# Gated recurrence with logarithm and exponential on ScalarE, larger expert tiles, loads issued a stage earlier, other orders

**Profile.** The page is one execution under the profiler, slowest core; times in us unless marked ns, Lnnn a source line. Parts: engine busy times, 40 slices in busy tenths (PEclk is TensorE's granted clock), DMA queues, the critical chain, the costliest instruction groups (busy, mean ns, idle before and its releaser), DMA issues. The chain is left out here.

```text
span 2898.8 us, 46615 instructions
## 1 busy us (share of the span) xinstructions
PE 2404.2 (83%) x15636; PEld 1764.5 (61%) x15636; DVE 1769.0 (61%) x4318; ACT 1326.8 (46%) x3308; POOL 836.8 (29%) x777
## 2 busy tenths in 40 slices
PE   4777699999995899698999999778687878647774
PEld 3555456666664677467898999645455555425553
DVE  6666688888885888540000000065689999957884
ACT  1222167777774445342222222133456666535663
POOL 1000056666663444430000000170111212114553
PEclk9999899999998999799999999889899999968996
DMA  3000010100102301611121211340100000010001
GB/s 75 1 0 0 25 35 28 33 29 29 33 24 84 128 32 40 175 68 35 61 68 61 67 61 61 77 132 24 28 22 15 22 15 14 6 36 19 19 16 51
DMA packets 135221, 126.87 MB, mean 44 GB/s; under 512 B 44720, under 2 KB 126455, under 8 KB 134184
## 3 DMA queue, kind: packets, MB, share of 16 engines
q1 hardware_dynamic: 120936, 104.02, 12.1%
q0 software_dynamic: 5760, 12.87, 1.5%
q10 hardware_dynamic: 8384, 8.24, 0.9%
HBM read 82.30 MB, written 40.95 MB: 43 GB/s over the span
## 5 line engine op out<-in xcount | busy, mean ns | idle before, releaser
L1949 DVE COPY ex_y<-ex_ps_y 112x512 f32<-112x512 f32 x40 | 27.7, 691 | 519.2 <-PE ex_ps_y L1916 519.2
L1916 PE MATMUL ex_ps_y<-moe_w,ex_hT 128*112 128x256 f32 x1280 | 282.9, 379 | 0.0
L1938 ACT ACTIVATE ex_hT<-ex_ps_h 128x448 f32<-128x448 f32 x160 | 86.9, 543 | 408.0 <-PE ex_ps_h L1906 408.0
L876 ACT ACTIVATE ca_es<-ca_scores,ca_nm 125x112 f32<-125x112 f32 x1024 | 257.3, 402 | 27.6 <-DVE ca_nm L735 27.5
L1906 PE MATMUL ex_ps_h<-ex_xT,moe_w 128*128 128x224 f32 x1280 | 251.0, 355 | 1.1 <-ACT ex_xT L1930 1.1
L1916 PEld LDWEIGHTS ex_ps_y<-moe_w,ex_hT 128*112 128x112 f32 x1280 | 223.7, 177 | 46.4
L1906 PEld LDWEIGHTS ex_ps_h<-ex_xT,moe_w 128*128 128x128 f32 x1280 | 244.0, 192 | 4.4 <-ACT ex_xT L1930 1.5
L1980 POOL DMA_INDIRECT co_rows<-expert_out,moe_batch_slots x64 | 63.8, 997 | 622.0 <-issue 622.0
L735 DVE TENSOR_REDUCE ca_nm<-ca_scores 125x8 f32<-125x896 f32 x192 | 198.9, 1075 | 45.5 <-PE ca_scores L824 45.5
L937 POOL TENSOR_TENSOR ca_folded<-ca_es 125x896 f32<-125x896 f32 x96 | 200.2, 2085 | 72.1 <-ACT ca_es L876 65.1
L824 PE MATMUL ca_scores<-ca_qm,ca_kT 64*125 64x448 f32 x768 | 179.8, 572 | 5.5 <-ACT ca_es L876 3.0
(11 more groups left out here) (472 smaller groups left out, 5795.7 us busy)
## 6 DMA issues: line engine op xcount, KB each, us to landing
moe_w<-L_ffn_moe_w SPq DMA_DIRECT2D x16, 1024.0 KB, 16.5
ca_ct<-ctx SPq DMA_DIRECT2D x32, 375.0 KB
expert_in<-ma_zeros SPq DMA_DIRECT2D x7, 1280.0 KB
ex_xr<-expert_in SPq DMA_DIRECT2D x40, 224.0 KB, 2.7
expert_out<-ex_y SPq DMA_DIRECT2D x40, 224.0 KB, 2.4
ck_ct<-ctx ACTq DMA_DIRECT2D x16, 375.0 KB
ck_ct<-ctx SPq DMA_DIRECT2D x16, 375.0 KB
lc_cx<-context_by_head SPq DMA_DIRECT2D x64, 64.0 KB
```

Source lines behind the costliest of these rows:

```text
L876: last = nc.scalar.activation(es[:, t, a * S:(a + 1) * S], ps_s[0:TN, 2 * i + h // 4, h % 4 * S:(h % 4 + 1) * S], ACT.Exp, bias=nm[:, t, a ...
L1916: last = nc.tensor.matmul(ps_y[p % 2][0:S, b * D:(b + 1) * D], hT[:, p % 2, f, b * S:(b + 1) * S], w2s[:, p // PER, f], start=f == 0, stop ...
L1938: nc.scalar.activation(hT[:, p % 2, 2 * h:2 * h + 2].rearrange("p f n -> p (f n)"), ps_h[h][:, 0:2 * R2], ACT.Gelu).then_inc(g_done[h], 1)
```

**Timings so far.**

| | us |
|---|---|
| median of 3 runs | 2903.91 (2903.59 to 2906.33) |
| profiled execution | 2900.65, span 2898.8 |
| TensorE busy | 2404.2 (83%) |
| VectorE busy | 1769.0 (61%) |
| ScalarE busy | 1326.8 (46%) |
| GpSimd busy | 836.8 (29%) |
| second product of the experts, TensorE | 282.9 |
| recurrence, a scan over 448 columns, VectorE | 1.09 |
| recurrence, a normalising operation, VectorE | 0.45 |
| recurrence, two table loads of ScalarE a pair | 1.28 each |
| TensorE's first waits for loads: combine, cross-attention, dispatch | 16.4, 15.0, 11.5 |

**Task.**

```python
# layer 0: linear attention, softmax cross-attention with the context, then
#   causal self-attention and a mixture of 8 experts (top 2, capacity 1120 each):
act = gelu(einsum('ech,ehf->ecf', exp_in, moe_w1))
exp_out = einsum('ecf,efh->ech', act, moe_w2)
# layer 1: gated recurrence (per token: decay a, gate i, value v from ternary weights)
#   a = sigmoid(...), signal = sqrt(max(1 - a*a, 1e-8)) * sigmoid(i) * v
log_dc = log(clip(dc, 1e-10, None))            # in chunks of 64 tokens
cum_decay = exp(cumsum(log_dc, axis=2))
weighted = vc / clip(cum_decay, 1e-10, None)
intra = cum_decay * cumsum(weighted, axis=2)
chunk_states = intra_c + cd_c * state[:, None, :]
#   then a gated feed-forward with 8-bit rounded activations
# layer 1: linear cross-attention with the context, and a last 8-bit projection
```

**Modification.** In the recurrence the normalised rows come from ScalarE (a scale and a shift per row); the eight scans of the decay become one scan over the concatenated chunks; the inverse of the cumulated decay is exp(-ln(.)), and the square root exp(0.5 ln(.)), both on ScalarE; the carry into the second chunk is one product and one sum; the orders of the steps on all engines differ. Experts take three tiles of up to 384 rows (3 x 128; the last of an expert 352). Weights and first rows of cross-attention and of the context stream are loaded in the stage ahead. In the combine the sums stand behind the context stream's steps. In linear attention the output product goes to another PSUM bank.

```diff
-                    last = nc.vector.scalar_tensor_tensor(x, ps_v[0:S, b * D:(b + 1) * D], rr[:, b:b + 1],
+                    last = nc.vector.scalar_tensor_tensor(x, ps_t[0:S, b * D:(b + 1) * D], rr[:, b:b + 1],
...
+                if later(k):
+                    pe.wait_ge(x2_done[p], k)
...
-                if not (isinstance(k, int) and item(k, p) == 0):
-                    pe.wait_ge(x2_done[1 - p], k + p)
+                after(k, p, pe, vb_done)
...
+                pe.wait_ge(xnT_done, item(k, p) + 1)
                 for b in range(2):
                     for i in range(DC):
-                        last = nc.tensor.matmul(ps_v[0:S, b * D:(b + 1) * D], gT[:, i, b * S:(b + 1) * S],
+                        last = nc.tensor.matmul(ps_t[0:S, b * D:(b + 1) * D], gT[:, i, b * S:(b + 1) * S],
...
+class CrossLoads:
+
+
+
+    def __init__(self, nc, own, ctx, w):
+        sb = lambda n, s, d=FP32: own.enter_context(nc.sbuf_tensor("ca_" + n, s, d))
+        sem = own.enter_context(semaphores(nc, "ca_in_"))
+        self.ctx, self.w = ctx, w
+        self.wt = {m: sb("w" + m, [P, DC, D]) for m in "qkvo"}
+        self.bias = {m: sb("b" + m, [P, DC]) for m in "qk"}
+        self.bv = sb("bv", [TN, D])
+        self.bo = sb("bo", [S, D])
+        self.ct = sb("ct", [TN, 2, TC, D])
+        self.weights, self.ready = sem("weights_loaded"), [sem(f"c_ready{i}") for i in range(2)]
+
+    def rows(self, sp, b, p):
+        sp.dma_start(self.ct[:, p], self.ctx[b].rearrange("(c t) n -> t c n", c=TC)).then_inc(self.ready[p], 16)
+
+    def load(self, sp):
+
+        w, loaded = self.w, self.weights
+        for m in "qkvo":
+            sp.dma_start(self.wt[m][:], w["W" + m].rearrange("(c p) n -> p c n", p=P)).then_inc(loaded, 16)
+        for m in "qk":
+            sp.dma_start(self.bias[m][:], w["b" + m].rearrange("(c p) -> p c", p=P), allow_slow_non_contiguous=True).then_inc(loaded, 16)
+        sp.dma_start(self.bv[:], w["bv"].rearrange("(a n) -> a n", a=1).to_broadcast([TN, D])).then_inc(loaded, 16)
+        sp.dma_start(self.bo[:], w["bo"].rearrange("(a n) -> a n", a=1).to_broadcast([S, D])).then_inc(loaded, 16)
+        for p in range(2):
+            self.rows(sp, p, p)
...
+            side.load(sp)
+            side.fetch_first(sp)
...
+    def fetch_first(self, eng):
+
+        for p in range(self.ring()):
+            self.fetch(eng)(0, p)
+
+    def fetch(self, eng, since=0):
         def fn(k, p):
 
+            if isinstance(k, int) and self.n(k, p) < since:
+                return
...
-            pipeline(pe, count, [(offsets, 0), (side.key(pe, 0, 1, 2, 3), 2), (side.gathered(pe), 3), (side.exps_t(pe, 0, 1, 2), 2),
+            pipeline(pe, count, [(side.key(pe, 0, 1, 2, 3), 2), (offsets, 2), (side.gathered(pe), 3), (side.exps_t(pe, 0, 1, 2), 2),
...
+    BL = 3
+    R = BL * P
+    PER = -(-CAP // R)
+    LAST = CAP - (PER * BL - 1) * P
     FC = F // P
+    HB = 3
...
+                for f in range(FC):
+                    if not (isinstance(k, int) and FC * n(k, p) + f < HB):
+                        pe.wait_ge(g_done, FC * n(k, p) + f - HB + 1)
+                    for i in range(DC):
+                        last = nc.tensor.matmul(ps_h[(FC * p + f) % HB][:, 0:count(p)], w1s[:, p // PER, i, f * P:(f + 1) * P],
+                                                xT[:, p % 2, i, 0:count(p)], start=i == 0, stop=i == DC - 1)
+                    last.then_inc(h_done, 1)
 
             def down(k, p):
-                after(k, p, pe, y_done, 2)
-                for b in range(2):
+                for b in range(BL):
+                    r = rows_of(p, b)
+                    if not (isinstance(k, int) and n(k, p) < 1):
+                        pe.wait_ge(y_done, BL * (n(k, p) - 1) + b + 1)
                     for f in range(FC):
-                        if b == 0 and f % 2 == 0:
-                            pe.wait_ge(g_done[f // 2], n(k, p) + 1)
-                        last = nc.tensor.matmul(ps_y[p % 2][0:S, b * D:(b + 1) * D], hT[:, p % 2, f, b * S:(b + 1) * S],
+                        if b == 0:
+                            pe.wait_ge(g_done, FC * n(k, p) + f + 1)
+                        last = nc.tensor.matmul(ps_y[b][0:r, 0:D], hT[:, p % 2, f, b * P:b * P + r],
                                                 w2s[:, p // PER, f], start=f == 0, stop=f == FC - 1)
-                last.then_inc(m2_done, 1)
+                    last.then_inc(m2_done, 1)
...
+                for f in range(FC):
+                    act.wait_ge(h_done, FC * n(k, p) + f + 1)
+                    nc.scalar.activation(hT[:, p % 2, f, 0:count(p)], ps_h[(FC * p + f) % HB][:, 0:count(p)], ACT.Gelu).then_inc(g_done, 1)
...
+            act.wait_ge(side.b_made, 2 * count)
+            following.fetch_first(act)
...
-            pipeline(dve, count, [(some, 0), (side.lows_null(dve), 2), (side.scaled_null(dve), 3)], count)
-            for b in range(NB):
-                last = V.bn_aggr(stats.mv[:, b, :], stats.st[:, b, :])
-            ch.link(last)
+            pipeline(dve, count, [(side.lows_null(dve), 2), (side.scaled_null(dve), 3), (some, 2)], count)
...
+            ch.link(V.scalar_tensor_tensor(shift[:], ln.mv[:, :, 0], -1.0, ln.rs[:], ALU.mult, ALU.mult))
+            ch.link(V.tensor_scalar(grow[:], ln.rs[:], 1.0, None, ALU.add))
+            ch.link(V.tensor_tensor(shrink[:], ln.rs[:], rs2[:], ALU.mult))
+            V.tensor_tensor(lower[:], shift[:], rs2[:], ALU.mult).then_inc(norms_done, 1)
...
-                after(k, p, dve, "xx_done")
-                rows.normed(2 * n(k, p), xl[:, 0])
-                rows.normed(2 * n(k, p) + 1, xl[:, 1]).then_inc(m["xl_done"], 1)
                 got(k, p, dve, "xl_done")
                 after(k, p, dve, "qf_done")
-                for b in range(2):
-                    i = 2 * n(k, p) + b
-                    r = rs2[:, i:i + 1] if isinstance(i, int) else rs2[:, bass.ds(i, 1)]
-                    last = V.scalar_tensor_tensor(h[:, b], xl[:, b], r, g_pre[:], ALU.mult, ALU.mult)
-                ch.link(last)
+                ch.link(V.tensor_tensor(h[:], xl[:], g_pre[:].unsqueeze(1).to_broadcast([S, 2, D]), ALU.mult))
...
-                V.tensor_scalar(flat(aT), ps_at[:, 0:2 * N2], 1e-10, None, ALU.max).then_inc(m["at_read"], 1)
+                V.tensor_scalar(opens[:, :, 0:CH + 1:CH], ps_at[:, 0:2 * N2].rearrange("p (j n) -> p j n", n=S)[:, :, 0:CH + 1:CH], 1e-10, None, ALU.max)
+                V.scalar_tensor_tensor(flat(aT), ps_at[:, 0:2 * N2], 1e-10, flat(inside), ALU.max, ALU.mult).then_inc(m["at_read"], 1)
                 got(k, p, dve, "at_read")
-                for j in range(2 * DC):
-                    for lo, hi in ((0, CH), (CH, S)):
-                        last = V.tensor_tensor_scan(cum[:, j, lo:hi], aT[:, j, lo:hi], zero[:, 0:hi - lo], 1.0, ALU.mult, ALU.add)
-                ch.link(last)
-                ch.link(V.tensor_scalar(rc[:], cum[:], 1e-10, None, ALU.max))
-                ch.link(V.reciprocal(rc[:], rc[:]))
+                ch.link(V.tensor_tensor_scan(flat(cum), flat(aT), flat(opens), 0.0, ALU.mult, ALU.add))
+                V.tensor_scalar(rc[:], cum[:], 1e-10, None, ALU.max).then_inc(m["rc_done"], 1)
 
             def d5(k, p):
                 ch.begin()
                 flat = lambda t: t[:].rearrange("p j n -> p (j n)")
                 got(k, p, dve, "st_done")
+                got(k, p, dve, "inverse_done")
                 V.tensor_tensor(flat(rc), ps_st[:, 0:2 * N2], flat(rc), ALU.mult).then_inc(m["wt_done"], 1)
                 got(k, p, dve, "wt_done")
                 ch.link(V.tensor_tensor_scan(flat(cs), flat(inside), flat(rc), 0.0, ALU.mult, ALU.add))
                 after(k, p, dve, "tr_done")
                 ch.link(V.tensor_tensor(rec[:], cum[:], cs[:], ALU.mult))
-                for j in range(2 * DC):
-                    last = V.scalar_tensor_tensor(rec[:, j, CH:S], cum[:, j, CH:S], rec[:, j, CH - 1:CH], rec[:, j, CH:S],
-                                                  ALU.mult, ALU.add)
-                last.then_inc(m["rec_done"], 1)
+                ch.link(V.tensor_tensor(carry[:], cum[:, :, CH:S], rec[:, :, CH - 1:CH].to_broadcast([P, 2 * DC, S - CH]), ALU.mult))
+                V.tensor_tensor(rec[:, :, CH:S], rec[:, :, CH:S], carry[:], ALU.add).then_inc(m["rec_done"], 1)
...
-            pipeline(dve, UN, [(d0, 0), (d6, 3), (d2, 1), (side.scaled(dve), 2),
-                               (integers(qf, qb, "qf_done", "tq_done", "qb_done"), 0), (side.lows(dve, 0), 1), (d3, 1), (side.lows(dve, 1), 1),
-                               (d8, 4), (side.lows(dve, 2), 1), (integers(q2f, q2b, "q2f_done", "t2_done", "q2b_done"), 3),
-                               (side.lows(dve, 3), 1), (d4, 2), (d5, 2), (d10, 5),
-                               (integers(q3f, q3b, "q3f_done", "t3_done", "q3b_done"), 4)], 4)
```

(105 more changed lines are left out.)

144 lines of the change are left out of this document (63 added, 81 removed).

**Outcome.** Faster: a run takes 4.1% less time than it did.

The changed kernel takes 2786.5 us (median of 4 runs, 2784.55 to 2789.1) against 2905.1 us: ratio 0.9592, 95% interval 0.9575 to 0.9609. That is 118.6 us less.

A forecast was written before the change was run, and what follows sets the result against it. The prediction held that no single engine bounds the kernel, each stage having its own limit. Gains of 58 + 38 + 50 + 18 + 20 = 184 us, with some waits turning into others, gave 2730 us, range 2670 to 2790.

The forecast's parts named there:

- the largest term: Gated recurrence: VectorE loses about 5.3 us of work per pair, giving 3.6 us per pair, 58 us.
- five gains: Recurrence 58, experts 38, early loads 50, combine 18 and linear attention 20 us, 184 us in sum.
- The forecast of two loads a pair: Recurrence, ScalarE: two table loads of 1.28 us per pair stay, since logarithm and tanh again alternate.
- Experts: 38 us expected: Experts: tiles of up to 384 tokens for 224, fewer, longer first matmuls and less start-up save 38 us.
- the tenth that was forecast: Experts: the second product streams nine blocks per expert instead of ten, saving a tenth of 282.9 us.
- The 10 us beyond the tenth: Experts: the rest of the 38 us, from fewer, longer matmuls in the first product and less start-up.
- Linear attention: 20 us expected: Linear attention: TensorE no longer waits 29.0 us for the output bank, counted as 20 us.
- The discount for VectorE: Linear attention: the 29.0 us bank wait was counted as only 20, because VectorE is busy there too.
- Early loads: 50 us expected: Loads a stage early: TensorE's first waits of 17.0, 16.4, 15.0 and 11.5 us mostly go, about 50 us.
- Combine's order: 18 us expected: Combine: exponentials' transposes no longer stand behind sums waiting for gathered rows, an 18.0 us wait, taken as 18.
- the loads' 16.4 us for this stage: Combine: TensorE's first wait of 16.4 us, expected to mostly go with early loads, within their 50 us.
- the way to the other side: Recurrence: ScalarE's longer chain adds 12 us per pair, 192 us back, near 2970 us; slower by over 0.2%: chance 0.03.

**Why the time was in the range, and the largest term was wrong.**

The kernel went from 2905.1 to 2786.5 us. The forecast was 2730 us with 2670 to 2790 as range, from five gains that sum to 184 us. The direction and most of the places were right; the largest gain, the recurrence, was not there. The time is only 3.5 us inside the range, and that with luck: 7.6 us of the gain come from stages that the sum did not hold, and terms that were too small made up for part of those that were too large.

**The main cause of the 118.6 us lies outside the recurrence**, in four places: the combine's order, the experts' tiles, linear attention's output bank and the early loads. Each was undone alone in the changed kernel:

| undone alone | time, us | ratio to before (after: 0.9592) | in its own stages, by first starts |
|---|---|---|---|
| the combine's order on VectorE | 2824.8 | 0.9726 | 29.0 us |
| expert tiles of 384 rows | 2818.8 | 0.9704 | 29.6 us |
| linear attention's output bank | 2814.3 | 0.9701 | 26.9 us |
| early loads | 2812.3 | 0.9696 | 22.9 us |
| the whole new recurrence | 2799.7 | 0.9645 | 3.3 us |

The profiled executions differ by 111.4 us. Of these, 26.9 go with the bank, 28.9 with the tiles, 18.6 with the combine's order while the loads are late, 22.9 with the early loads, 5.0 lie in the recurrence and 7.6 in the stages behind it: 109.9 us together. The 29.0 us of the order in the table hold 10.5 us of the early loads, which come only with the new order.

**Recurrence: 58 us expected, 5.0 came (539.4 to 534.4 us).** The step that failed was the last one, from work to time. The forecast put all three engines near 22 us of work a pair, and took VectorE's relief as time, 3.6 us a pair, because it was the busiest engine. The work came out nearly as forecast: by the busy shares, VectorE went from 27.2 to 22.4 us a pair and ScalarE from 19.2 to 23.2, with TensorE at 24.6. The 2.95 us reciprocal, the normalisation and seven scans left VectorE, which went from 90% to 75% busy. But a pair of batches still took 29.8 us, after 30.2 (from one pair to the next, over ten pairs), because a chain of waits sets this time, and no engine's sum of work. With the new orders the root stands near the end of ScalarE's list, behind both table loads of 1.28 us, and nothing lies between it and its users: GpSimd's signal (1.26 us), TensorE's transposes, TensorE's last products of the values, and ScalarE again. In the kernel before, the signal was ready some 12.4 us ahead of its transposes; in the changed kernel they wait for it in every pair, and VectorE waits 4.0 us a pair behind them.

What shows the chain: with the two logarithms replaced by exponentials, which leaves out the logarithm and with it the two table loads, the pair took 27.1 us and the kernel 2748.2 us; the recurrence lost 41.8 us for the 41.1 us of table loads taken from ScalarE. With square root and reciprocal back on the old engines and all else new, the kernel took 2795.8 us, the recurrence 536.7 us and the pair 30.5 us, and TensorE's waits for VectorE's last step, the recurrent state, grew from 9.2 to 48.3 us. So with these orders it matters little which of the two engines has the inverse. Which of the other parts of the new recurrence (single scan, normalisation on ScalarE, orders) give and which take was not separated; the new steps with the root early in the list, as before, were not tried.

A link of the chain became slower as well, in the changed kernel. TensorE, kernel after, while it waits for the signal and then behind it (columns: stretch, length, busy us with counts of TensorE, its weight loads, VectorE, ScalarE and GpSimd, granted clock, DMA share, GB/s):

```profile
2220.00:2223.00 3.00, 0.54 (x4) 0.39 (x4) 0.00 (x0) 2.99 (x7) 1.85 (x2) 1.00 0.00 0
2223.00:2226.20 3.20, 3.20 (x9) 1.30 (x9) 3.02 (x3) 0.58 (x2) 1.86 (x2) 0.63 0.00 0
```

Behind its wait of 2.55 us the granted clock was 0.63, a mean of the levels of 2.4 and 1.2 GHz, and the four products of the values took 3.02 us. They took 3.0 to 3.7 us in nine of 15 pairs and 1.95 to 1.98 us in the other six. ScalarE waits for them. With the square root and the reciprocal back on the old engines, where TensorE hardly waits for the signal, they took 1.9 us. What the lower clock costs the pair was not tried.

The Trainium skill, "ScalarE: Activation LUTs", What ACT_TABLE_LOAD costs, gives about 1283 ns for the load itself, and the trace agrees at 1283 ns; it adds some 1.38 us of draining at each change of set. No such drain shows here: the run without table loads gained 2.7 us a pair for two of them, and the second load starts 0.02 us after the logarithm ahead of it has ended (2219.13 to 2219.15 us).

The forecast of two loads a pair held, but not where they stand: one falls between logarithm and exponential, directly ahead of the signal. The same page, Table sets, lists a set that holds both functions, and gives one load for a logarithm followed by an exponential; in this trace a second load stands between them in all 16 pairs, and that decides here.

**Experts: 38 us expected, 28.9 came.** The mechanism held (with tiles of 224 rows the stage took 543.7 us again, against 514.1). TensorE's second product fell from 282.9 to 252.8 us busy, the tenth that was forecast; the first only from 251.0 to 247.2. The 10 us beyond the tenth were a guess about start-up, and too high.

**Linear attention: 20 us expected, about 27 came.** The discount for VectorE was not needed: with the old bank the next stages started 26.9 us later, nearly all of the 1.9 us per pair. The granted clock of the stage fell with it, from 0.98 to 0.95, and the two parts were not separated.

**Early loads: 50 us expected, 22.9 came.** The sum counted nearly whole first waits (17.0 + 16.4 + 15.0 + 11.5 us). Behind them other first work was waiting as well. With all early loads undone, cross-attention waited 14.4 us for its rows again, and only 3.0 us of it reached the next stage; causal attention and dispatch took 9.4 us more, the combine 10.5. The recurrence's first wait was 14.9 us again instead of 7.9, and the stage took 534.2 us, no longer than with the early loads.

**Combine's order: 18 us expected, 18.6 came by itself.** With the new order and late loads the combine takes 157.3 us, against 175.9 before. The early loads take off another 10.5 us, and only with the new order: with the old order and the early loads, the combine takes 175.8 us, and TensorE waits 29.3 us for one exponential. So the order's term was right, and the loads' 16.4 us for this stage were not wholly there.

**What was not in the sum:** the stages behind the recurrence, untouched, took 7.6 us less at a higher granted clock. And the way to the other side, a pair longer by 12 us through ScalarE's chain, named the right chain with the wrong size: the chain consumed the gain and no more.

**What to carry to other kernels.**

When the busiest engine is relieved, follow what the next pair waits for, through every engine, before taking the relief as time: 90% busy was one link in a ring of waits through four engines. Look at how long a result lies ready before it is used: the signal had 12.4 us before the change and none after, and from then on the two table loads ahead of the root cost their full 2.6 us a pair. Whether moving the root forward again gives this back was not tried. An early load pays only where nothing else, such as an in-order engine waiting for gathered rows, holds the same consumer back: in the combine it gave nothing with the old order and 10.5 us with the new one. The surest gains here were a bank that two products shared and ten blocks that could be nine.

**What the runs showed of the hardware beyond what I expected.**

**VectorE and GpSimd in each other's way.** VectorE's scan with two SBUF operands takes 1.09 us alone and 2.04 us when GpSimd's product of 1.27 us started 0.17 us ahead of it; with only GpSimd's order changed it was 1.09 us in all 16 pairs. With square root and reciprocal back on the old engines, VectorE's rounding to bf16 went from 0.42 to 1.15 us beside GpSimd, while the reciprocal kept its 2.95 us beside it. The Trainium skill, "SBUF — State Buffer", Who interferes with whom, says that a VectorE instruction with two SBUF inputs contends with a GpSimd instruction that reads SBUF, as does one in a two-port mode, where the later one blocks fully. The trace agrees for scan and rounding: the scan is 0.95 us longer, of the 1.10 us that GpSimd's product still ran.

**A clock that small changes tip over.** The stages behind the recurrence have the same code in all kernels, yet took 307.8 us in the kernel after and 315.2 to 315.8 us in others. Busy time in stretches of 40 us (columns as in the stretches above), kernel after, then the kernel in which only GpSimd's order in the recurrence differs:

```profile
2479.00:2519.00 40.00, 24.25 (x75) 13.79 (x76) 26.13 (x80) 15.99 (x26) 18.13 (x9) 0.72 0.03 7
2519.00:2559.00 40.00, 31.18 (x167) 22.40 (x166) 31.70 (x97) 25.62 (x54) 19.43 (x9) 0.98 0.09 20
```

```profile
2479.00:2519.00 40.00, 25.60 (x79) 14.76 (x80) 25.19 (x78) 16.27 (x27) 18.92 (x9) 0.72 0.03 7
2519.00:2559.00 40.00, 32.75 (x139) 22.63 (x137) 26.81 (x80) 20.88 (x44) 18.62 (x9) 0.81 0.09 20
```

In the first 40 us TensorE is busy for some 25 us and the granted clock, a mean of its levels of 2.4 and 1.2 GHz, is 0.72 in both. In the next, one has 0.98 and does 167 matmuls, the other 0.81 and 139. Three of the profiled kernels had the higher clock here (after, old output bank, early loads undone), the others not, so some 8 us of any comparison in this document may be this and not the edit; that is why the table above also gives the difference inside each stage. What tips it was not tried.
